# Matmuls on the idle half of TensorE's rows at both ends of a two-stream attention loop, and side work at other slots

**Profile.** One profiled execution on the slowest core, in us unless ns is written; L12 is line 12 of the kernel. 1 busy time (PEld: TensorE's weight loads), 2 busy tenths in 40 slices (PEclk: granted clock), 3 DMA queues, 4 the chain that ended last, 5 costly groups with the idle time before them and its releaser, 6 DMA issues.

```text
span 1555.5 us, 33003 instructions
## 1 busy us (share of the span) xinstructions
PE 1439.9 (93%) x11110; PEld 784.8 (50%) x11110; DVE 1166.4 (75%) x2632; ACT 1022.5 (66%) x1742; POOL 722.4 (46%) x654
## 2 busy tenths in 40 slices
PE   7988999999999989999999999999899899998777
PEld 4433444444444445555555544455455465555545
DVE  7675888888888887766766788788977678734677
ACT  1365767676767666777777676767587677765434
POOL 2323363637364544553524354534756444464551
PEclk8698999999999999999999999999999999969999
DMA  7435343434343434554555434355577577568652
GB/s 208 124 92 182 96 144 111 125 109 129 106 123 115 137 109 122 175 177 138 188 164 171 149 120 128 115 156 158 169 226 245 172 222 228 169 202 267 207 159 87
DMA packets 176389, 242.00 MB, mean 156 GB/s; under 512 B 58023, under 2 KB 94974, under 8 KB 176222
## 3 DMA queue, kind: packets, MB, share of 16 engines
q1 hardware_dynamic: 145786, 181.18, 38.7%
q0 software_dynamic: 10752, 29.37, 6.0%
q10 hardware_dynamic: 19684, 29.33, 5.4%
HBM read 152.53 MB, written 91.44 MB: 157 GB/s over the span
## 4 chain that ended last, share of the span: by engine, by line
PE 61%; DVE 19%; DMA 6%; SPq 5%; issue 4%; POOL 2%; ACT 2%; DVEq 0%; ACTq 0%; POOLq 0%
PE pS L661 17%; PE pV L703 12%; DVE negm L952 6%; PE pG L727 6%; PE pG L736 4%; PE pG L749 3%; PE pG L830 3%; PE pG L838 3%; PE pS L667 3%; PE pG L822 2%; PE pT L682 2%; DVE x L1259 1%; DMA d_rec<-scr 1%; DMA rb<-d_rec 1%; PE pG L798 1%
## 5 line engine op out<-in xcount | busy, mean ns | idle before, releaser
L952 DVE TENSOR_REDUCE negm<-pS 128x1 f32<-128x512 f32 x1024 | 657.6, 682 | 241.8 <-PE pS L667 235.2
L1404 ACT ACTIVATE ee<-pT,slp 128x512 f32<-128x512 f32 x1024 | 649.0, 684 | 221.1 <-PE pT L688 218.6
L661 PE MATMUL pS<-ka,qa 62*128 62x512 f32 x1024 | 474.2, 497 | 51.9 <-DVE negm L952 40.6
L682 PE MATMUL pT<-qa,ka 64*128 64x512 f32 x1024 | 474.9, 498 | 1.7 <-ACT ee L1404 1.7
L661 PEld LDWEIGHTS pS<-ka,qa 62*128 62x128 f32 x1024 | 193.8, 189 | 310.5 <-issue 292.3
L703 PE MATMUL pV<-ee,vv 128*32 128x512 f32 (+1 forms) x2048 | 284.9, 629 | 0.0
L667 PE MATMUL pS<-mAB,tri 64*128 64x64 bf16 x2048 | 240.2, 198 | 0.0
L688 PE MATMUL pT<-mAB,tri 64*128 64x64 bf16 x2048 | 237.9, 197 | 0.0
L1591 POOL TENSOR_TENSOR raw<-raw,rope 128x512 f32<-128x512 f32 x61 | 78.2, 1282 | 297.8 <-DVE sh L992 297.7
L682 PEld LDWEIGHTS pT<-qa,ka 64*128 64x128 f32 x1024 | 193.1, 189 | 11.2 <-issue 10.4
L667 PEld LDWEIGHTS pS<-mAB,tri 64*128 64x128 bf16 x2048 | 117.7, 98 | 135.6 <-issue 102.2
(11 more groups left out here) (199 smaller groups left out, 2160.7 us busy)
## 6 DMA issues: line engine op xcount, KB each, us to landing
d_part<-parts SPq DMA_DIRECT2D x63, 512.0 KB, 2.9
qa<-d_part SPq DMA_DIRECT2D x378, 64.0 KB
wb<-in_wb SPq DMA_DIRECT2D x77, 256.5 KB
xg<-d_x SPq DMA_DIRECT2D x77, 256.0 KB, 2.8
d_y<-yb ACTq DMA_DIRECT2D x77, 256.0 KB, 3.2
ka<-d_part SPq DMA_DIRECT2D x128, 128.0 KB
xT<-in_xT SPq DMA_DIRECT2D x16, 512.0 KB, 3.8
ka<-d_part SPq DMA_DIRECT2D x128, 64.0 KB
```

Of the source, the lines that this page charges most:

```text
L661: e.matmul(pS[:, k, :], qa[g % 4][r, i, t * 128:t * 128 + 128].bitcast(F32R), ka[g % 4][r, i, :].bitcast(F32R), start=True, stop=False)
L682: e.matmul(pT[:, k, :], ka[g % 4][r, i, kt * 128:kt * 128 + 128].bitcast(F32R), qa[g % 4][r, i, :].bitcast(F32R), start=True, stop=False)
L952: e.tensor_reduce(negm[:, g % 2, j, t + k:t + k + 1], pS[:, k, :], AX, ALU.max, negate=True).then_inc(s_max, 1)
L1404: e.activation(ee[:, k, d % 7, :], pT[:, k, :], ACT.Exp, scale=slp[:, 6, h:h + 1]).then_inc(s_exp, 1)
```

**Old kernel.**

| what | value |
|---|---|
| median of 3 runs | 1556.32 us |
| the profiled execution, its time / its span | 1557.3 / 1555.5 us |
| mean granted TensorE clock of the profiled execution | 0.962 |
| TensorE (matmul) busy | 1439.9 us, 93% |
| VectorE busy | 1166.4 us, 75% |
| ScalarE busy | 1022.5 us, 66% |
| GpSimd busy | 722.4 us, 46% |
| DMA | 242.00 MB, 156 GB/s |

**Computes.**

```python
def attn(x, qkv_w, proj_w, proj_b, slopes):
    q, k, v = qkv(x)                      # [16, 16, 512, 16] each
    q, k = rope(q), rope(k)
    attn = einsum('bhqd,bhkd->bhqk', q, k) * D ** -0.5
    attn = attn + where(diff > 0, 0, diff) * slopes * 8.0
    out = einsum('bhqk,bhkd->bhqd', softmax(attn), v)
    return out.reshape(B, N, C) @ proj_w.T + proj_b

def ffn(X, routing_W, expert_bias, sW1, sb1, sW2, sb2, rW1, rb1, rW2, rb2):
    shared = silu(X @ sW1 + sb1) @ sW2 + sb2
    activation = sqrt(softplus(X @ routing_W.T + expert_bias))
    top_vals, top_idx = top_k(activation, 2)
    combine = sum(one_hot(top_idx, 8) * top_vals[..., None], axis=-2)
    y = silu(X @ rW1[e] + rb1[e]) @ rW2[e] + rb2[e]      # for each expert e
    return shared + einsum('ne,end->nd', combine, y)

x = layernorm(x + attn(x))
x = layernorm(x + ffn(x))
```

**Modification.** A function `beside` issues one score matmul on the half of the rows that the real one does not use: in slots 0 to 13 into `pT`, in slots 512 to 525 into `pS`. Its results are not read. The bias is added in four pieces, one for each 128 rows. The statistics of each half are split around the two residual additions. The search for the top two is cut in halves. Other constants move steps by a slot or more.

```diff
-SHUFFLE = (2, 2, 2, 5)
-ROPE = (1, 1, 1, 2, 2)
+SHUFFLE = (2, 2, 1, 5)
+ROPE = (1, 1, 2, 2, 2)
-ASSEMBLE = -4
+ASSEMBLE = -5
-PAIR = 9
-BIASX, LAST_BIASX = 56, 48
+PAIR = 10
+BIASX = (55, 58, 60, 61)
+LAST_BIASX = (48, 48, 48, 48)
 RESIDUAL = (61, 65)
+STATS = (61, 65)
-TOP2 = (74, 75)
+TOP2 = (73, 74, 74, 75)
-TABLE = (77, 78, 79, 80, 81, 82)
-SCATTER = (78, 79, 80, 81, 82, 83, 84, 84)
+TABLE = (78, 79, 80, 81, 82, 83)
+SCATTER = (79, 79, 81, 82, 83, 84, 85, 85)
-GATE = 85
-DOWN = (87, 88)
-BASE_OUT = 97
+GATE = 84
+DOWN = (88, 89)
+BASE_OUT = 103
...
+        def beside(p, s, k):
+            g, i, t, hh = s // 8, (s // 4) % 2, 2 * (s % 2) + k, (s // 2) % 2
+            r = slice(64 * hh, 64 * hh + 62)
+            e.matmul(p[:, k, :], qa[g % 4][r, i, t * 128:t * 128 + 128].bitcast(F32R),
+                     ka[g % 4][r, i, :].bitcast(F32R), start=True, stop=True)
...
                 if 0 <= d < NC:
                     turned_rows(d, k)
+                if 0 <= s < LAG:
+                    beside(pT, s ^ 2, k)
+                if NC <= s < NC + LAG:
+                    if s == NC:
+                        e.wait_ge(s_max, 2 * NC)
+                    beside(pS, (d & -4) + (0, 2)[d // 2 % 2 == 0], k)
...
-            e.wait_ge(s_zb, b + 1)
+            e.wait_ge(s_zb, 4 * b + 2 * j + 2)
...
-            for t in (2 * j, 2 * j + 1):
-                link(e.bn_stats(st[:, 0, t, :], z[:, t, :]))
+            link(e.bn_stats(st[:, 0, 2 * j, :], z[:, 2 * j, :]))
+
+        def statistics(b, j):
+            link(e.bn_stats(st[:, 0, 2 * j + 1, :], z[:, 2 * j + 1, :]))
...
         def top(b, n):
-            if n == 1:
-                linked()
+            linked()
...
+        def chosen_one(b, n):
             linked()
             link(e.tensor_reduce(rm[:, n, :], R(3), AX, ALU.max))
...
-        def add_bias(b):
-            e.wait_ge(l_x, 16 * (b + 1))
-            if b == 0:
-                e.wait_ge(l_w, 272)
-            e.tensor_tensor(z[:, :, :], z[:, :, :], pb[:, :].rearrange("p (t c) -> p t c", t=1).broadcast_to([128, 4, C]),
-                            ALU.add).then_inc(s_zb, 1)
+        def add_bias(b, t):
+            if t == 0:
+                e.wait_ge(l_x, 16 * (b + 1))
+                if b == 0:
+                    e.wait_ge(l_w, 272)
+            e.tensor_tensor(z[:, t, :], z[:, t, :], pb[:, :], ALU.add).then_inc(s_zb, 1)
```

More of the change, by code:

```diff
@@ L1330, in _ @@
                     residual(b, j)
+            for j in range(2):
+                if (b := due(s, STATS[j])) >= 0:
+                    statistics(b, j)
             if (b := due(s, VAR1)) >= 0:
@@ L1335, in _ @@
             for n in range(2):
-                if (b := due(s, TOP2[n])) >= 0:
+                if (b := due(s, TOP2[2 * n])) >= 0:
                     top(b, n)
+                if (b := due(s, TOP2[2 * n + 1])) >= 0:
+                    chosen_one(b, n)
             if 0 <= (b := due(s, PLACE)) < SPARSE:
@@ L1679, in _ @@
                     add_pair(2 * b + p)
[L1680 to L1683, removed]
+            for t in range(4):
+                if 0 <= (b := due(s, BIASX[t])) < NB - 1:
+                    add_bias(b, t)
+                if s == 32 * (NB - 1) + LAST_BIASX[t]:
+                    add_bias(NB - 1, t)
             if (b := due(s, VAR1)) >= 0:
```

**Forecast.** The prediction took TensorE to bound the kernel over the steady stretch. From 1556.3 us it subtracted 7 for the start, 5 for the end and 1 for the other moves: 1543 us, range 1534 to 1553.

**After the run.** Change in run time: -1.3%.

The changed kernel took 1537.18 us (median of 10 runs, 1524.79 to 1545.05) against 1557.64 us of the kernel before (10 runs, 1550.97 to 1562.57): a ratio of 0.9865, 95% interval 0.9832 to 0.9898. The change made it 1.35% faster. Its profiled execution has a span of 1534.0 us, against 1555.5.

What follows compares the result with a forecast made beforehand.

Steps and rivals of the forecast that it cites:

- the one for the moves: Moved steps, top-two search in shorter operations and bias in four pieces: 1 us in all; waits for the maxima total 40.6 us.
- the one for the start of the loop: From 44 to 61 us, five slots fall from 3.58 to about 2.2 us at full clock: 7 us, passed on.
- the 5 us: End of the loop: some 27 us at half clock would run at 1.00, giving 5 us, not 13.
- One reading of the kernel before: End of the loop: the clock, 0.50 from 1362 to about 1389 us, is 1.00 again after the turned stream ends.
- a full ScalarE and busy transfers: End: ScalarE busy 14 of 20 us from 1368, DMA share 0.6 to 0.9, so 5 us taken, not 13.
- I expect 1.00 at both ends: Start and end of the loop: added matmuls fill the idle half like the other stream, lifting the clock from 0.50.
- the 2.2 I had put down: Start: a slot with two qkv matmuls falls from 3.58 to about 2.2 us; VectorE needs 1.38 for its maxima.
- The strongest way to a slower kernel: Both ends: added loads and matmuls do not overlap, 28 slots pay, transfers delay last batches: 1566 us; slower by over 0.5%: 0.04.
- off the path: The bias on GpSimd becomes four shorter pieces off the path; counted within the 1 us for all the other moves.

**Why the prediction was right or wrong.**

The prediction said 1543 us, in a range of 1534 to 1553; the change brought the kernel from 1557.64 to 1537.18 us. Direction and range held, and the gain was 20 us where 13 had been expected. Of its three terms the one for the moves was far too small, and the one for the start of the loop is not steadily there.

The main cause of the outcome is two things of like size. First, at the ends of the loop, where only one of the two attention streams runs, matmuls on the other half of the rows bring TensorE's clock back to 1.00 sooner, above all behind the last score. Alone they took the kernel to 1541.44 us, ratio 0.9916. Second, the moves, alone 1546.98 us, ratio 0.9948. Of the moves, the cut of long side operations into pieces is the part that pays (alone 1543.09 us, ratio 0.9911), while the moved places alone cost time (1559.93 us, ratio 1.0028). The added matmuls with the cut and without the moved places were not run; multiplied, their ratios give 0.983, an estimate, better than the whole change.

- **The clock at the end.** The prediction took 1.00 in place of 0.50 after the last score, and 5 us for it. The mechanism was right in the main. Of the size, the 5 us were at the low edge of what it gave alone, 0.53% (interval 0.32 to 0.74), 5 to 11 us; on top of the moves it gave 0.28% give or take 0.3, about 4 us. With both ends' matmuls alone, the last exponential followed the last score by 38 us instead of 48. The clock did fall there too, but was back after about 3 us in all four profiled kernels with these matmuls; it was 0.50 for 24 to 34 us in five of the six others. One reading of the kernel before was wrong: the clock did not return because the turned stream had ended. It was 1.00 from 1392 us, and the last turned score came at 1403.7 us, so one stream beside other work had the clock back by itself. What brought it back is not shown. I had discounted the gain for a full ScalarE and busy transfers. In the changed kernel ScalarE did become the full engine (3.96 of 4 us), and its last exponential came 41 us after the last row maximum began, still well below the 48 us of before. That the half of the rows matters, and not the number of matmuls, a control showed: as many matmuls on the half already in use took 1569.54 us, with the clock at 0.50 from 1364 to 1398 us in the profile. In three of its ten executions the clock was up for longer, so the idle half is what makes the return regular, not the only way to it.
- **The clock at the start.** "I expect 1.00 at both ends" failed here. With the filling matmuls the clock came back at 64, 60 or 49 us in three profiled executions of three kernels, from 0.50 since about 32; without them it came back at 64 to 67. Over all executions the start's matmuls did little for the clock: with them alone its mean was 0.963, against 0.961 without and 0.970 with the end's. Why it came back at 49 us in one of them is not known. The prediction's 7 us were worked out for a clock that is up from 44 us on. Alone, the start's matmuls gave 0.18% (interval -0.04 to 0.41); taking them out of the changed kernel cost 0.55% give or take 0.4, some 9 us. So the 7 us hold for the changed kernel within its spread and not for the matmuls alone. Where the clock did come back, a slot with projection matmuls took 1.95 us (slots begin at 50.36, 52.30 and 54.27 us) instead of 3.58, better than the 2.2 I had put down.
- **What the filling costs.** The strongest way to a slower kernel was that the added loads and matmuls would not overlap. They did: at half clock the two streams started together, and the slot stayed at 3.58 us. On the half already in use they did not: the first exponential came 6.7 us later. The 1566 us put down for that case do not follow from its terms either, as 28 slots with two matmuls of 0.5 us are 28 us.
- **The moves.** "I give all this 1 us" is the step that failed most: they gave 0.52%, about 8 us. I had called the bias addition on GpSimd off the path. Its result was not the point. While it ran for 2.39 us, a VectorE cast of 0.17 us took 1.94 us and ended 0.04 us after it; behind the cast stood row maxima that TensorE needs. Cast and subtraction of the maxima fell from 459 and 252 ns on average to 215 and 186 ns with the cut alone, and eleven middle batches took 854.5 us, where kernels without cut and moved places took 859.2 to 863.6. That this blocking is what cost TensorE its time is clear only in batch 14, where the subtraction beside the bias lasts 2.26 us of a 7.05 us idle time of TensorE. In the middle batches about 3 us of the gain stand where the top two are searched and about 4 around the bias, and TensorE's idle time is hardly less than without the cut (28.8 us against 28.9 to 33.3), so the way of the gain there stays open. The Trainium skill states the blocking in "SBUF — State Buffer", section "Who interferes with whom": a VectorE instruction with two SBUF inputs contends with a GpSimd instruction that reads SBUF, a cast can contend in certain modes, and the one that issues first blocks the other until it is done. The trace agrees: GpSimd's addition started 0.49 us before the cast, and they ended together. Whether this cast ran in such a mode no run shows.
- **Where the moves pay.** The places took back in the middle batches what the cut won there (859.2 to 863.6 us for eleven batches without either, 854.5 with the cut alone, 860.0 with both, and 880.2 with the places alone in a slow execution), but they shortened a stall of batch 14, in which TensorE had stood idle for 7.05 us behind a gather, the bias and the shared expert's sum. The stretch around it, 14.5 us in the kernel before and 12.8 to 12.9 with added matmuls only, took 11.1 us with the cut, 8.4 with the places and 7.1 in the changed kernel. What each single constant does, and what bias, statistics and search are worth by themselves, was not tried.

**What to carry to other kernels.**

An operation whose result nobody waits for can still be on the path: look for short operations of the neighbour engine that end with it, see whether the engine that limits the kernel really stands idle behind them, and cut the long one into pieces. When the scores run on one half of TensorE's rows for tens of microseconds, look at the granted clock there; free matmuls on the other half can pay, but measure each end alone, and by the clock of all executions, as one profile can be the exception. And time a change of many constants in groups: here the moved places alone made the kernel slower, and the pieces alone were worth more than pieces and places together.

**What the runs showed of the hardware that was not expected.**

- TensorE's clock does not go by its busy time in the profile. With added matmuls on the other half and 4.00 of 4.00 us busy it stayed at 0.50 from 48 to 56 us in one kernel, and in the changed kernel it was 1.00 from about 49 us. "TensorE: Matmul & The Clock Gate" of the Trainium skill, in the part on the HAM clock gate, says that a monitor sets the clock by how busy the engine has recently been, at one of two levels. The two levels agree with the rows (0.50 and 1.00). The control adds that as many matmuls on the half already in use mostly do not bring the clock where those on the idle half do (ratio 1.0062 against 0.9916; mean clock 0.960 against 0.973, averaged over the executions).
- One stream alone does not always lose the clock: in one execution without any added matmul it was 1.00 for the 20 us after the last score, then 0.50 for about 3 us and 1.00 again, and that execution was 11 us faster than the median of its kernel (1536.09 against 1546.98 us). The cut alone had two such executions of twelve, 1531.41 us at a mean clock of 0.974 and 1535.61 at 0.971, where the others had 0.958 to 0.966.
- A GpSimd operation on SBUF holds up a small cast of VectorE to its end: 174 ns at the least, 1955 at the most in the kernel before, where GpSimd's bias addition took 2386 ns. Beside GpSimd's rotary addition (1.27 us) the same cast took 0.57 to 1.18 us.
